# Two engines evict the attention's accumulator: ScalarE head a's half, VectorE head b's

### What is the reference?

```python
x = x + L0_attn(layernorm(x)); x = x + L0_ffn(layernorm(x))      # state-space layer, 8 experts
qkv = (layernorm(x) @ Wqkv + bqkv)                               # 16 heads of 64
scores = einsum('bqhd,bkhd->bhqk', q, k) / sqrt(64) + slopes * -|i - j|
probs = softmax(scores)
x = x + einsum('bhqk,bkhd->bqhd', probs, v).reshape(B, L, D) @ Wout + bout
x = x + L1_ffn(layernorm(x))                                     # low rank, gelu
```

### What does the change do?

Head a's copy is taken from VectorE and given to ScalarE as an activation with the identity function, issued after the exponential of the step three after the unit's last. It signals `ua_ev`; VectorE's copy of head b goes on signalling `u_ev`. TensorE and the transfer queue wait for both.

```diff
@@ pe_attention
                     if j == U_FIRST[u] and u >= 1:
                         pe.wait_ge(u_ev, u)
+                        pe.wait_ge(ua_ev, u)
@@
+        def act_unit_end(act, j):
+
+            if j < 0:
+                return
+            u = 4 * STEPS[j][0] + STEPS[j][1]
+            if j == U_LAST[u]:
+                act.wait_ge(pv_mm, j + 1)
+                if u >= 2:
+                    act.wait_ge(u_nm, u - 1)
+                act.activation(stA[0:65, u % 2, :], pY[0:65, 0:512],
+                               AF.Identity).then_inc(ua_ev, 1)
+
         def act_attention(act):
             for i in range(NSTEP):
                 act.wait_ge(sc_mm, i + 1)
                 if i >= 4:
                     act.wait_ge(pv_mm, i - 3)
                 act.activation(eS[:, i % 4, :], pS2[i % 2][:, :], AF.Exp).then_inc(sc_ex, 1)
+                act_unit_end(act, i - 3)
+            for j in range(NSTEP - 3, NSTEP):
+                act_unit_end(act, j)
@@ dve_attention
                     dve.wait_ge(pv_mm, j + 1)
                     if u >= 2:
                         dve.wait_ge(u_nm, u - 1)
-                    dve.tensor_copy(stA[0:65, u % 2, :], pY[0:65, 0:512])
                     dve.tensor_copy(stB[:, u % 2, :], pY[:, 512:1024]).then_inc(u_ev, 1)
@@ sp_attention
                 sp.wait_ge(u_ev, u + 1)
+                sp.wait_ge(ua_ev, u + 1)
@@ pe_wo
             pe.wait_ge(u_ev, 32)
+            pe.wait_ge(ua_ev, 32)
```

More of the change, by code:

```diff
@@ L1162, in build_program @@
         sc_mm, sc_ex, sc_al, pv_mm = sem("sc_mm"), sem("sc_ex"), sem("sc_al"), sem("pv_mm")
+        ua_ev = sem("ua_ev")
         u_ev, dn_st, dn_ld, rc_set = sem("u_ev"), sem("dn_st"), sem("dn_ld"), sem("rc_set")
```

### What did one profiled run look like?

How to read it: one execution, slowest core, us unless ns; L and a number is a source line. 1 busy time by engine, 2 the same in 40 slices (tenths; PEclk the granted TensorE clock), 3 DMA queues, 4 the chain that set the end, 5 groups by cost and what they waited for, 6 DMA issues and landing times.

```text
span 2708.7 us, 38004 instructions; the slowest of 8 cores (2693.9 to 2708.7 us)
## 1 busy us (share of the span) xinstructions
PE 2551.4 (94%) x13350; PEld 1115.4 (41%) x13350; DVE 1612.6 (60%) x2061; ACT 859.8 (32%) x1058; POOL 264.4 (10%) x268
## 2 busy tenths in 40 slices
PE   2899997999999999999999999998999999988798
PEld 1455553444444444444444444443323233323343
DVE  5455556674554736547365463776778777777712
ACT  2455551300000000000000000012768787774365
POOL 0000000000000000000000000002111111113700
PEclk9999997999999999999999999999999999999999
DMA  7111143393672837639185481814121021123302
GB/s 176 16 20 21 22 67 125 63 153 65 113 136 44 153 53 129 121 62 154 34 145 105 77 152 28 148 40 127 55 63 50 22 59 55 45 46 89 72 40 86
DMA packets 50051, 218.64 MB, mean 81 GB/s; under 512 B 15616, under 2 KB 15760, under 8 KB 31696
## 3 DMA queue, kind: packets, MB, share of 16 engines
q0 software_dynamic: 24192, 156.30, 33.9%
q1 hardware_dynamic: 24960, 59.83, 6.7%
q10 hardware_dynamic: 720, 0.09, 0.0%
HBM read 359.64 MB, written 12.85 MB: 138 GB/s over the span
## 4 chain that ended last, share of the span: by engine, by line
PE 80%; DVE 8%; DVEq 3%; issue 3%; ACT 3%; DMA 2%; SPq 0%; ACTq 0%
PE pY L969 11%; PE pG L969 11%; PE pR L969 11%; PE pY L950 5%; PE pR L950 5%; PE pG L950 5%; PE pR L495 4%; PE pY L1249 3%; PE pS L1191 3%; PE pY L1251 3%; PE pT L1191 3%; PE pR L501 2%; PE pR L1232 2%; PE pY L1482 2%; PE pG L1232 2%
## 5 line engine op out<-in xcount | busy, mean ns | idle before, releaser
L1281 DVE TENSOR_TENSOR eS<-eS,toep 128x1024 bf16<-128x1024 bf16 x456 | 350.2, 780 | 130.6 <-ACT eS L1260 129.6
L969 PE MATMUL pY<-wout,win 128*128 128x512 bf16 x1368 | 324.7, 380 | 2.8 <-DVE xres L923 2.8
L969 PE MATMUL pG<-wout,win 128*128 128x512 bf16 x1368 | 324.6, 380 | 0.0
L969 PE MATMUL pR<-wout,win 128*128 128x512 bf16 x1360 | 321.5, 379 | 0.0
L1260 ACT ACTIVATE eS<-pR 128x1024 bf16<-128x1024 f32 x228 | 234.5, 1028 | 80.2 <-PE pR L1232 80.1
L1260 ACT ACTIVATE eS<-pG 128x1024 bf16<-128x1024 f32 x228 | 234.5, 1028 | 57.3 <-PE pG L1232 57.2
L1072 DVE TENSOR_TENSOR wacc<-pR,wacc 128x1024 f32<-128x1024 f32 x128 | 156.7, 1225 | 90.4 <-PE pR L969 90.3
L1072 DVE TENSOR_TENSOR wacc<-pG,wacc 128x1024 f32<-128x1024 f32 x128 | 156.7, 1225 | 89.2 <-PE pG L969 88.9
L1249 PE MATMUL pY<-eS,vt 128*65 128x512 bf16 x456 | 178.8, 392 | 30.7 <-DVE stB L1295 19.0
L1072 DVE TENSOR_TENSOR wacc<-pY,wacc 128x1024 f32<-128x1024 f32 x128 | 156.7, 1225 | 80.7 <-PE pY L969 80.5
L969 PEld LDWEIGHTS pY<-wout,win 128*128 128x128 bf16 x1368 | 134.1, 98 | 164.8 <-issue 4.6
(11 more groups left out here) (228 smaller groups left out, 3235.6 us busy)
## 6 DMA issues: line engine op xcount, KB each, us to landing
win<-w_in POOLq DMA_DIRECT2D x64, 1024.0 KB, 10.3
wout<-w_outT POOLq DMA_DIRECT2D x64, 1024.0 KB, 14.8
toep<-toep SPq DMA_DIRECT2D x8, 1984.0 KB, 9.8
xs<-x SPq DMA_DIRECT2D x16, 512.0 KB, 4.0
xres<-x SPq DMA_DIRECT2D x4, 2048.0 KB, 20.6
invb<-inv SPq DMA_DIRECT2D x64, 128.0 KB, 2.9
out<-xres SPq DMA_DIRECT2D x16, 512.0 KB, 2.6
ipw<-ipw POOLq DMA_DIRECT2D x24, 256.0 KB, 3.8
```

The costliest lines, as they stand in the source:

```text
L969: ins = pe.matmul(acc[n % 3][:, nh * 512:(nh + 1) * 512], win[c % 3][:, a, dt * 128:(dt + 1) * 128], wout[c % 3][:, a, nh * 512:(nh + 1) * ...
L1281: dve.tensor_tensor(es, es, toep[:, p % 2, :, off:off + 512], ALU.mult).then_inc(sc_al, 1)
```

### How fast was the old version?

| what | value |
|---|---|
| times of 3 runs | 2709.91, 2755.1, 3112.91 us (median 2755.1) |
| profiled execution, own time | 2710.25 us |
| its span, slowest core | 2708.7 us (cores 2693.9 to 2708.7) |
| granted TensorE clock of the cores | 0.983 to 0.986 |
| busy, share of span | PE 94%, DVE 60%, ACT 32%, POOL 10% |
| busy in 2110 to 2230 us (attention) | PE 116.23, DVE 94.64, ACT 94.87 of 120 us |
| busy in 2412 to 2476 us (last head pair) | PE 48.57, DVE 42.58, ACT 44.17 of 64 us |
| first and last copy to stB | 1899.4 us, 2476.0 us |

### What did the forecast say?

TensorE bounds the attention, and copies matter only through its wait for pY. About 1.8 us won at the last head pair against 1.5 us of new waits sums to about zero: 2711 us against 2710.25, range 2694 to 2757 us.

### What happened to the run time?

The kernel needs nearly the same time, 0.45% less.

The changed kernel took 2701.19 us (median of 6 runs), the kernel before 2710.98 us in the same series (6 runs); the ratio is 0.9955, with a 95% interval of 0.9934 to 0.9977. It is faster by 0.45%, about 12 us by the ratio (6 to 18 us by its interval; the two profiled executions are 11.1 us apart), more than the measurement is uncertain and far less than 2%. Single runs of either kernel reach above 3100 us because some cores are granted a lower clock in them; the ratio leaves such runs out.

What follows compares the result with a forecast made beforehand.

Steps and rivals of the forecast that it cites:

- the ceiling: Layer 1's attention: TensorE idle for VectorE's second copy, 19.0 us at 16 unit boundaries, the most parallel evictions could return.
- VectorE's relief of 21 us: One VectorE copy of about 0.67 us less per unit, 32 times; the 21 us lie mostly in VectorE's idle time.
- the step that places ScalarE's eviction: Ordinary unit boundary: eviction behind the exponential ending 2218.12 ends near 2218.72, where VectorE's copies ended (2218.67); no gain.
- new waits where TensorE did not wait: 15 boundaries where filler just covered the copies: later ScalarE finish opens waits, perhaps 0.1 us each, 1.5 us in all.
- the last head pair: No projection filler: eviction ends 0.44 us before VectorE's copy did, at three boundaries and the end, about 1.8 us won.
- The strongest rival: ScalarE's exponentials delayed 0.60 us at each of 32 units, 19 us unhidden, about 2730 us; no chance of its own given.

### Why was the prediction right in its verdict and wrong in its sum?

**The main cause.** The attention has 32 units (512 queries of one pair of heads), and TensorE may start a unit's value matmuls only when both halves of the accumulator of the unit before are copied out. Before the change VectorE made both copies, one after the other (1.3 us), and came to them late at about half of the boundaries between units; the change lets ScalarE do one as soon as the accumulator is finished, so the last copy ends earlier. Summed over the 31 boundaries, the time from a unit's last value matmul to the next unit's first one fell from 67.4 to 57.3 us (mean of 8 cores), and that is 10.1 of the 10.7 us by which the attention's steps became shorter.

**Right: what bounds, and the ceiling.** The prediction said that the copies matter only through TensorE's wait for VectorE's second copy, 19.0 us in 16 waits. The wait fell to 10.1 us, with 1.0 us for ScalarE's copy beside it. That VectorE's relief of 21 us would mostly fall into its idle time was right too: with an add of 0.73 us put on VectorE per unit, behind its copy, the ratio stayed at 0.9962 (0.9949 to 0.9976). So was the verdict within 2%: 19.0 us, all that the wait could return, is 0.7% of the time. The time lies within the range too, but that is no merit of the sum, which gave 2711 us and missed by 10 us; the range's lower end, 2694 us, is not worked out from it, nor from the times before.

**Wrong: the step that places ScalarE's eviction.** The prediction said that ScalarE issues the eviction behind the exponential which runs from 2217.10 to 2218.12 at the boundary it looked at, that the eviction would end near 2218.72, where VectorE's two copies ended, and that there is no gain there. That exponential is of the step *four* after the unit's last. TensorE computes the scores of the step three after *before* the unit's last value matmuls, so the exponential behind which the eviction stands is the one before. The row was there to be read, in the kernel before:

```profile
2216.12 1.02 ACT L1260 ACTIVATE eS<-pR 128x1024 bf16<-128x1024 f32 x1
...
2216.24 0.38 PE L1251 MATMUL pY<-eS,vt 128*128 128x512 bf16 x1
2216.55 0.39 PE L1232 MATMUL pG<-qk 64*128 64x512 bf16 x2
```

The scores of 2216.55 come after the unit's last value matmul of 2216.24 and so belong to the step four after; the exponential of the step three after had begun at 2216.12 and gave ScalarE free at 2217.10, 0.48 us after the value matmul's end. In the changed kernel the eviction began 0.10 to 0.61 us after that end at every boundary, and 0.15 us after it at most of them (core 5). With the eviction moved to where the prediction had put it, one exponential later, the kernel took 1.0016 of the time before (1.0005 to 1.0028), and the boundaries summed to 71.7 us. So the sum was wrong twice: for the real place it should have given a gain of about 0.5 us at the boundary it looked at (2.30 us before the change, 1.82 us after it), and for the supposed place it should have come out slower, since the eviction there began 1.40 us after the last value matmul and ended after the filler that had hidden the copies.

**Wrong: new waits where TensorE did not wait.** The prediction took 1.5 us for new waits at the 15 boundaries for which no wait for the copies was listed. On core 5 these became shorter instead, by 1.9 us together. At the six first, where the filler is longest, nothing moved (13.24 and 13.23 us together). At the other nine the filler did not quite cover the copies: before the change TensorE's matmul began 0.25 us after the last copy's end at each, just as at the boundaries with a listed wait. ScalarE's copy was named as releaser once in the changed kernel, for 1.0 us.

**Mis-sized: the last head pair.** Its three boundaries were to give 0.44 us each, 1.3 us. They gave 1.9 us as a mean over the cores (9.1 to 7.2 us; on core 5 2.6 us, 9.72 to 7.14). The mistake of one exponential is not the reason: with the eviction one exponential later they still gave 1.6 us. In the changed kernel VectorE's one remaining copy was the last at all three, on every core, so the end of ScalarE's, from which the 0.44 us were worked out, did not set them. The rest came where the prediction saw nothing: 1.8 us at the boundaries behind units 6 to 11 (12.2 to 10.4 us, mean over the cores) and 6.2 us at those behind units 12 to 27 (32.7 to 26.5 us).

**The strongest rival did not come.** That ScalarE's exponentials would be held up by 0.60 us at each of 32 units, for about 2730 us, needed them to be on TensorE's path there. At a boundary TensorE itself is waiting, and issues no new scores; ScalarE is idle behind the next exponential anyway (0.97 us at the boundary at 2212.77 us of the changed kernel). Even with both copies on ScalarE, twice the load, the attention's steps took 565.0 us, against 575.1 us before the change.

**What is left.** In the changed kernel VectorE's copy still ends the wait at 8 of core 5's boundaries, since it stands behind a backlog. At the boundary at 2212.77 us it began 0.79 us after the last value matmul, where ScalarE's began 0.43 us after it. With both copies on ScalarE, one after the other, the boundaries summed to 56.2 us, less than with one on each engine, and with one copy on each engine and VectorE made to wait for ScalarE's to 64.7 us. By time the first of these two measured 0.9975 (0.9950 to 1.0001) and the second 0.9989 (0.9963 to 1.0016), so neither is told from the change by its time, and both comparisons rest on the traces.

### What carries over to other kernels?

Where an accumulator has one buffer, the time that counts is when its last copy ends, and this depends more on the queue that a copy stands in than on how long it takes: the same eviction gave 0.45% ahead of an exponential and lost 0.16% behind it. To place an instruction in another engine's order, name the step of each row beside it from the program's order of issue, not from its nearness in time; in a pipeline some steps deep, the row that looks like the neighbour may be of the next step. Where two engines wait for each other, taking load off the one that is late helps only if what is taken stood in front of the signal: 0.73 us of work put behind the signal cost nothing that the times show (0.9962 of before with it, 0.9955 without).

### What did the runs show of the hardware?

**GpSimd's multiply stretches VectorE's.** Part of the backlog that makes VectorE late at its copy comes from here. In the changed kernel, timeline of GpSimd and VectorE ahead of the unit boundary whose last value matmul ends at 2212.77 us (core 5):

```profile
2208.02 1.52 POOL L1377 TENSOR_TENSOR OT<-stA,invb 64x512 bf16<-64x512 f32 x1 [15.18 <-DMA invb<-inv]
2209.60 1.62 POOL L1379 TENSOR_TENSOR OT<-stB,invb 64x512 bf16<-64x512 f32 x1
```

```profile
2207.73 0.69 DVE L1298 TENSOR_TENSOR eS<-eS,toep 128x1024 bf16<-128x1024 bf16 x1 [0.22 <-ACT eS L1274]
2208.97 1.12 DVE L1298 TENSOR_TENSOR eS<-eS,toep 128x1024 bf16<-128x1024 bf16 x1 [0.56 <-ACT eS L1274]
2210.27 1.50 DVE L1298 TENSOR_TENSOR eS<-eS,toep 128x1024 bf16<-128x1024 bf16 x1 [0.17 <-ACT eS L1274]
2211.69 0.74 DVE L1204 TENSOR_SCALAR qk<-pT,bqkv 128x512 bf16<-128x512 f32 x1
```

The multiply alone takes 0.69 us, beside GpSimd's two 1.12 and 1.50 us; each of them ends 0.55 us behind the end of one of GpSimd's (2209.54 and 2211.22). The Trainium skill, page "SBUF — State Buffer", section "SBUF: two separate sides", says that a VectorE instruction with two inputs in SBUF and a GpSimd instruction that reads SBUF shut each other out of a shared port for the whole instruction. The trace agrees: the two long multiplies end as if most of their work had begun when GpSimd's ended. No run here moved GpSimd's multiplies, so what they cost in all, and at how many boundaries they are the reason for VectorE's delay, is not shown.

**ScalarE evicts 512 columns from the accumulator faster than VectorE when several follow each other.** Two of its copies began 0.47 us apart (2206.77 and 2207.24, with both on ScalarE), two of VectorE's 0.60 us apart (2217.40 and 2218.00 before the change). The Trainium skill, page "Perfetto Trace Analysis", section "Optimizing Scalar/DVE Operations", gives ScalarE the smaller overhead on PSUM, about 51 ns against about 125; the direction agrees with these rows.

**Each semaphore wait in front of a matmul costs TensorE about 0.11 us once it is satisfied.** TensorE's matmul began 0.25 us after the last copy's end with one semaphore for the copies (2218.67 to 2218.92, before the change), 0.36 us after it where VectorE's copy was last and its semaphore the first of the two waits (2214.23 to 2214.59, in the changed kernel), and 0.25 us where ScalarE's, the second wait, was last (2226.29 to 2226.54, with the eviction one exponential later). The trace records TensorE's waits one by one: in the changed kernel the one for VectorE's copy at 2214.27, the one for ScalarE's at 2214.38 and the one for the multiplied exponentials at 2214.48, though the last two had long been satisfied; before the change there are two, at 2218.71 and 2218.82. At 12 of core 5's boundaries the changed kernel pays this 0.11 us, an estimated 1.3 us. Turning the two waits round was not tried.
